# Local attention over 32 tokens: v as one product, eight transfers a unit, and one key order for every block

**Profile.** How to read it: one execution, slowest core, us unless ns; L and a number is a source line. 1 busy time by engine, 2 the same in 40 slices (tenths; PEclk the granted TensorE clock), 3 DMA queues, 4 the chain that set the end, 5 groups by cost and what they waited for, 6 DMA issues and landing times. The chain is left out here.

```text
span 5461.5 us, 198836 instructions
## 1 busy us (share of the span) xinstructions
PE 4916.6 (90%) x79698; PEld 3224.2 (59%) x79698; DVE 3683.0 (67%) x5907; ACT 3530.5 (65%) x7836; POOL 2977.3 (55%) x3701
## 2 busy tenths in 40 slices
PE   3888879998999989998999899998999878798998
PEld 1333357774777557774777567764777534575675
DVE  2777758873887467864888378755877344793883
ACT  3566658873888558873888378864887333673673
POOL 0000058871888368863888188844887000781880
PEclk7899989998999999999999999999999988999998
DMA  2100021110111111111111011110111100110111
GB/s 88 37 26 25 8 67 39 40 38 25 38 39 39 31 31 39 39 31 31 40 39 40 27 34 40 39 39 23 39 39 38 38 1 27 38 35 19 31 35 39
DMA packets 166650, 192.40 MB, mean 35 GB/s; under 512 B 49711, under 2 KB 119244, under 8 KB 164172
## 3 DMA queue, kind: packets, MB, share of 16 engines
q1 hardware_dynamic: 165708, 179.41, 12.2%
HBM read 44.87 MB, written 8.39 MB: 10 GB/s over the span
## 5 line engine op out<-in xcount | busy, mean ns | idle before, releaser
L795 POOL TENSOR_TENSOR arena<-arena 128x1024 f32<-128x1024 f32 x384 | 904.8, 2356 | 17.6 <-DVE arena L729 5.3
L548 PE MATMUL psum<-arena 128*128 128x512 f32 x1536 | 768.5, 624 | 115.5 <-DVE arena L729 55.9
L801 POOL TENSOR_TENSOR arena<-arena,att_rinv 128x1024 f32<-128x1024 f32 x384 | 730.5, 1902 | 56.8 <-POOL arena L795 2.6
L713 ACT ACTIVATE arena<-psum 64x256 f32<-64x256 f32 x1536 | 581.2, 378 | 263.8 <-PE psum L626 248.7
L439 POOL TENSOR_TENSOR arena<-arena,att_scale_qk 128x352 f32<-128x352 f32 x80 | 71.1, 928 | 1228.6 <-PEq L2128 598.9
L737 DVE TENSOR_REDUCE att_ssq<-arena 128x16 f32<-128x1024 f32 x384 | 464.4, 1209 | 138.6 <-ACT arena L659 138.6
L755 DVE TENSOR_REDUCE att_den<-arena 128x8 f32<-128x512 f32 x384 | 263.5, 686 | 432.9 <-ACT arena L690 432.9
L635 PEld LDWEIGHTS psum<-arena 128*128 128x128 f32 x3072 | 410.5, 196 | 190.1 <-issue 175.1
L729 DVE TENSOR_TENSOR arena<-psum,arena 128x512 f32<-128x512 f32 x768 | 490.9, 681 | 0.0
L342 PE MATMUL psum<-hn,ffn_w 128*114 (+3 forms) x972 | 452.5, 617 | 32.4 <-ACT L360 32.4
L548 PEld LDWEIGHTS psum<-arena 128*128 128x128 f32 x1536 | 269.4, 195 | 358.2 <-issue 290.5
(11 more groups left out here) (206 smaller groups left out, 10316.6 us busy)
## 6 DMA issues: line engine op xcount, KB each, us to landing
arena<-arena SPq DMA_DIRECT2D x768, 64.0 KB, 2.0
arena<-arena SPq DMA_DIRECT2D x1536, 32.0 KB, 1.9
arena<-arena SPq DMA_DIRECT2D x128, 128.0 KB, 2.3
arena<-parts SPq DMA_DIRECT2D x384, 32.0 KB
arena<-in_L_wqkv SPq DMA_DIRECT2D x7, 1536.0 KB, 7.2
xres<-xa SPq DMA_DIRECT2D x32, 256.0 KB, 2.3
parts<-arena SPq DMA_DIRECT2D x16, 384.0 KB, 2.9
arena<-in_L_wo SPq DMA_DIRECT2D x7, 512.0 KB, 7.2
```

The source lines that it names most:

```text
L548: mm = nc.tensor.matmul(ps[:, side, :], s.h[:, tile % NT, :], att.wqkv[:, at:at + GW], start=True, stop=True, skip_group_check=True)
L713: ins = nc.scalar.activation(dst, src, ACT.Copy)
L795: nc.gpsimd.tensor_tensor(flat(s.qkr[:, n % 2, :, :]), flat(s.cos[:, :, :]), flat(s.sin[:, :, :]), ALU.add).then_inc(s.s_rotated, 1)
L801: nc.gpsimd.tensor_tensor(qk, qk, s.rinv[:, :].unsqueeze(2).to_broadcast([P, 2 * GH, HD]), ALU.mult).then_inc(s.s_normalised, 1)
```

**Timings so far.**

| what | value |
|---|---|
| time, median of 3 runs | 5457.94 us (5451.3 to 5461.81) |
| the profiled execution's own time | 5463.28 us |
| its span | 5461.5 us |
| mean granted TensorE clock | 0.947 |
| PE busy | 4916.6 us (90%) |
| VectorE (DVE) busy | 3683.0 us (67%) |
| ScalarE (ACT) busy | 3530.5 us (65%) |
| GpSimd (POOL) busy | 2977.3 us (55%) |
| in the attention, stretch 1500 to 1600 us: PE, DVE, ACT, POOL busy | 99.59, 79.63, 82.84, 85.95 us of 100 |
| the same stretch: granted clock, DMA share | 1.00, 0.15 |

**Computes.**

```python
HEADS, DIM_HEAD, WINDOW, DEPTH = 16, 64, 32, 6      # x is 4 x 1024 x 128

def local_attention(q, k, v):
    w, nw = WINDOW, n // WINDOW
    bq, bk, bv = (t.reshape(b, h, nw, w, d) for t in (q, k, v))
    def look(t):
        p = jnp.pad(t, ((0, 0), (0, 0), (1, 0), (0, 0), (0, 0)))
        return jnp.concatenate([p[:, :, :nw], p[:, :, 1:]], axis=3)
    bk2, bv2 = look(bk), look(bv)
    mask = (it < jb) | (it > jb + w) | (jb == -1)
    sim = jnp.einsum('bhwie,bhwje->bhwij', bq, bk2) * 8.0
    attn = jax.nn.softmax(jnp.where(mask, -jnp.finfo(sim.dtype).max, sim), -1)
    return jnp.einsum('bhwij,bhwje->bhwie', attn, bv2).reshape(b, h, n, d)
```

**Patch.**

- k: a group has nine key places of 128 columns in a row, the eight blocks of two tiles behind a copy of the last block of the tile before them. A unit's k is copied out of PSUM by one instruction of 512 columns in place of two of 256, and in units of odd tiles another, of 128 columns, fills the place in front.
- scores: each query block takes the two places "prior, own", whatever its parity; the mask follows.
- v: one product of the whole 128x128 tile with 512 columns, in place of four of 128x64 with 256 columns.
- values: odd blocks take v from the copied tile where it stands in the half that they need, and from `vt`, a turned copy made by DMA, where not; even blocks take it from `vs`.
- DMAs: eight a unit in place of six (two of 64 rows into `vt`, two of 64 rows into `vs`, four of 32 rows into `vs`), with three buffers in place of two.

```diff
+    KEYS = (1 + NT * P // W) * P
-        self.kt, top = m.carve(top, [P, 3 * 1024])
-        self.vt, top = m.carve(top, [P, self.U, 2, 4, HD])
-        self.vs, top = m.carve(top, [P, 2, 2, 4, HD])
+        self.kt, top = m.carve(top, [P, self.G * self.KEYS + P])
+        self.vn, top = m.carve(top, [P, self.U, 2, 4, HD])
+        self.vt, top = m.carve(top, [P, 3, 4, HD])
+        self.vs, top = m.carve(top, [P, 3, 2, 4, HD])
...
         def k_place(tile, g, block):
-            b = (tile * NB + block) % (NT * NB)
-            return 1024 * g + 512 * (b % 2) + 128 * (b // 2)
+            return s.KEYS * g + P * (1 + (tile * NB + block) % (NT * NB))
...
             for c in range(4):
                 for b in range(NB):
-                    even, odd = (b, b - 1) if b % 2 == 0 else (b - 1, b)
-                    at, to = k_place(tile, g, even), k_place(tile, g, odd)
-                    step = to - at
+                    at = k_place(tile, g, b) - P + 32 * c
...
-                        keys = s.kt[rows, at + 32 * c:at + 32 * c + 2 * step].rearrange("p (s x) -> p s x", s=2)[:, :, 0:32]
+                        keys = s.kt[rows, at:at + 2 * P].rearrange("p (s x) -> p s x", s=2)[:, :, 0:32]
...
             done(pe, s.s_v_copied, n - 1)
-            for b in range(2):
-                for p in range(2):
-                    at = (2 * G + g) * GW + p * GW // 2
-                    mm = nc.tensor.matmul(ps[HD * p:HD * (p + 1), 2, b * GW // 2:(b + 1) * GW // 2], s.h[:, tile % NT, HD * b:HD * (b + 1)],
-                                          att.wqkv[:, at:at + GW // 2], start=True, stop=True, skip_group_check=True)
-            mm.then_inc(s.s_v_projected, 1)
+            at = (2 * G + g) * GW
+            nc.tensor.matmul(p_v, s.h[:, tile % NT, :], att.wqkv[:, at:at + GW], start=True, stop=True,
+                             skip_group_check=True).then_inc(s.s_v_projected, 1)
...
-                        v = s.vt[rows, n % U, b // 2, c, :] if b % 2 else s.vs[rows, n % 2, b // 2, c, :]
+                        if b % 2:
+                            v = s.vn[rows, n % U, p, c, :] if b // 2 == p else s.vt[rows, n % 3, c, :]
+                        else:
+                            v = s.vs[rows, n % 3, b // 2, c, :]
...
-            src = p_kt.rearrange("p (c i s t) -> p c i s t", c=4, i=2, s=2)
-            for slot in range(2):
-                at = k_place(tile, g, slot)
-                ins = nc.scalar.activation(s.kt[:, at:at + 256].rearrange("p (i c t) -> p c i t", i=2, c=4), src[:, :, :, slot, :], ACT.Copy)
+            src = p_kt.rearrange("p (c b t) -> p c b t", c=4, b=NB)
+            at = k_place(tile, g, 0)
+            if tile % NT == NT - 1:
+                last = s.kt[:, s.KEYS * g:s.KEYS * g + P].rearrange("p (c t) -> p c t", c=4)
+                nc.scalar.activation(last, src[:, :, NB - 1, :], ACT.Copy)
+            ins = nc.scalar.activation(s.kt[:, at:at + GW].rearrange("p (b c t) -> p c b t", b=NB, c=4), src, ACT.Copy)
...
-            done(sp, s.s_values_weighted, n - 2)
+            done(sp, s.s_values_weighted, n - 3)
+            signal = s.s_v_shifted[n % 3]
             for p in range(2):
-                first, second = slice(HD * p, HD * p + 32), slice(HD * p + 32, HD * (p + 1))
-                sp.dma_start(s.vs[first, k % 2, :, :, :], s.vt[first, k, :, :, :]).then_inc(s.s_v_shifted[k % 2], 16)
-                sp.dma_start(s.vs[second, k % 2, 1, :, :], s.vt[second, k, 0, :, :]).then_inc(s.s_v_shifted[k % 2], 16)
-                sp.dma_start(s.vs[second, k % 2, 0, :, :], s.vt[second, before, 1, :, :]).then_inc(s.s_v_shifted[k % 2], 16)
+                both, prior, own = (slice(HD * p + lo, HD * p + hi) for lo, hi in ((0, HD), (0, 32), (32, HD)))
+                other = HD * (1 - p)
+                sp.dma_start(s.vt[both, n % 3, :, :], s.vn[other:other + HD, k, p, :, :]).then_inc(signal, 16)
+                sp.dma_start(s.vs[both, n % 3, 1, :, :], s.vn[32:P - 32, k, p, :, :]).then_inc(signal, 16)
+                sp.dma_start(s.vs[own, n % 3, 0, :, :], s.vn[0:32, k, p, :, :]).then_inc(signal, 16)
+                sp.dma_start(s.vs[prior, n % 3, 0, :, :], s.vn[P - 32:P, before, p, :, :]).then_inc(signal, 16)
```

More of the change, by code:

```diff
@@ L499, in __init__ @@
         self.s_v_copied = sem("band_v_copied")
-        self.s_v_shifted = [sem(f"band_v_shifted{i}") for i in range(2)]
+        self.s_v_shifted = [sem(f"band_v_shifted{i}") for i in range(3)]
         self.s_values_weighted = sem("band_values_weighted")
@@ L510, in phase @@
         H2 = HD // 2
-        SHIFTS = 16 * 6
+        SHIFTS = 16 * 8
         ps = m.psum
@@ L531, in shifted @@
             if n >= 0:
-                eng.wait_ge(s.s_v_shifted[n % 2], SHIFTS * (n // 2 + 1))
+                eng.wait_ge(s.s_v_shifted[n % 3], SHIFTS * (n // 3 + 1))
         def k_place(tile, g, block):
-            b = (tile * NB + block) % (NT * NB)
-            return 1024 * g + 512 * (b % 2) + 128 * (b // 2)
+            return s.KEYS * g + P * (1 + (tile * NB + block) % (NT * NB))
         def pe_qk(pe, n):
@@ L699, in act_v @@
             done(act, s.s_v_projected, n)
+            shifted(act, n - G)
             done(act, s.s_values_weighted, n - U)
-            shifted(act, n - G)
-            nc.scalar.activation(s.vt[:, n % U, :, :, :].rearrange("p b c d -> p (b c d)"), p_v, ACT.Copy).then_inc(s.s_v_copied, 1)
+            nc.scalar.activation(s.vn[:, n % U, :, :, :].rearrange("p b c d -> p (b c d)"), p_v, ACT.Copy).then_inc(s.s_v_copied, 1)
         def act_out(act, n):
@@ L832, in _ @@
                     sp_shift(sp, n)
-                shifted(sp, UNITS - 2)
-                shifted(sp, UNITS - 1)
+                for n in range(UNITS - 3, UNITS):
+                    shifted(sp, n)
             @block.tensor
@@ L1985, in shape_constants @@
             b, k = i // 32, np.arange(HD)
-            own = (k[None, :] // 32) == (b[:, None] % 2)
+            own = (k[None, :] // 32) == 1 + 0 * b[:, None]
             after_query, before_window = k[None, :] % 32 > i[:, None] % 32, k[None, :] % 32 < i[:, None] % 32
             prior[:, :, :] = np.where(np.where(own, after_query, before_window), MASKED, 0)[:, None, :]
-            prior[0:32, [0, TILES], 32:64] = OFF
+            prior[0:32, [0, TILES], 0:32] = OFF
         else:
@@ L2136, in _ @@
                         nc.vector.memset(band.kt[:, :], 0.0)
-                        nc.vector.memset(band.vt[:, :, :, :, :], 0.0)
+                        nc.vector.memset(band.vn[:, :, :, :, :], 0.0)
                     else:
```

**Predicted.** A chain through ScalarE and VectorE, not TensorE, paces every second unit. Per four units -0.28 (v product), -0.06 and +0.23 (k copies) give -0.11 us, times 96 -11 us; lower clock some microseconds more: 5444 us, range 5402 to 5468.

**After the run.** Faster: a run takes 0.59% less time than it did.

The kernel took 5426.39 us (median of 5 runs, 5418.25 to 5433.84) against 5457.97 us for the kernel before (5 runs): a ratio of 0.9941, 95% interval 0.9928 to 0.9955, or 31.6 us less. The profiled execution of after took 5418.25 us, its span 5416.5 us, at a mean granted clock of 0.950 (before: 0.947).

The account below looks back on a forecast made before the run.

Parts of the forecast that it names:

- The closed chain: Attention, every second unit: scores, ScalarE copies, exponential, VectorE sums and rotation, next q and k product set the pace, not TensorE.
- The v product, once in two units: TensorE's v product: one whole product about 0.94 us against 1.08 for four halves, saving 0.14 us a pair of units.
- The k copies: ScalarE's k copies on the chain: a unit of an even tile gains 0.06 us, one of an odd tile loses 0.23.
- the eight transfers ... stay off the path: SyncE's transfers take about 5.2 of a unit's 7.3 us, are used three units later, so add no time.
- The lower clock: Where the granted clock falls, TensorE alone sets the pace; each unit gains the full 0.14 us, some microseconds more.
- The strongest way to slower: Whole v product saves nothing, only k copies count: +0.17 us for four units, +16 us, 5474; slower by over 0.2%: 0.16.

**Why the prediction was right in its direction and half as large as the gain.**

The kernel took 5426.4 us where 5444 was forecast and 5458 measured before; the range, 5402 to 5468, held it. The forecast fall was 14 us, the measured one 31.6.

**The main cause.** Two parts of the change made the gain. The v product as one 128x128 product: with it alone put back into halves, the kernel took 5451.4 us, 25.0 more. And the third buffer for the shifted v, with which SyncE's wait moved from the values of two units back to three: on the kernel before, that alone gave 5440.5 us, 18.1 less than the 5458.6 measured beside it; and with that wait alone put back in the kernel after, it took 5448.0 us, 21.6 more. The key part alone, on the kernel before, came to 5461.1 us, no difference that can be told. From these times, product, buffer and keys would make 40 us of 31.6. Inside a layer they add up: over units 8 to 55 of the third layer the mean unit fell by 0.054 us with the buffer alone, rose by 0.057 with the halves put back and by 0.017 with the keys alone, which makes 0.094 against the 0.091 measured (7.368 to 7.277). So the eight transfers' layout is worth nothing that can be told there, by 0.003 us a unit about 1 us in 384, an estimate. Whether the 8 us that remain lie in the first and last units of a layer or in the spread of the runs (5418 to 5434 for the kernel after) was not settled.

**The closed chain: right.** The prediction said that not TensorE's sum but a chain sets the pace in every second unit: scores, the copies of ScalarE, exponential, VectorE's sums and rotation, then the q and k product. With the two ScalarE copies that stage the next tile moved off this chain and TensorE's work the same, the kernel took 5372.1 us, 54.3 less than the kernel after, and the unit fell from 7.28 to 7.11 us. That is more than the whole change brought, and the stretch in question had shown TensorE 99% busy.

**The v product, once in two units: right in kind, 0.14 us a little too large.** Half of 1.88 us for two whole products, set against 1.08 for the halves, gave 0.14; from start to start the product fell by 0.053 us and the turning behind it by 0.058, together 0.111. Half products put back in the kernel after brought both back (1.015 and 1.156 us). The page "TensorE: Matmul & The Clock Gate" of the Trainium skill, "Part 2: What happens when you issue a matmul", says that weight loads can be pulled ahead of running matmuls; by that the turning's gain would be a load taken early, and the traces agree. Before, the first load for the turning began at 1504.29, with the turning at 1504.30; after, it began at 1506.95, 0.37 us ahead of the turning at 1507.32:

```profile
1504.29 0.86 PEld L559 LDWEIGHTS psum<-ident,arena 128*128 128x128 f32 x8 [0.38 <-issue]
1504.30 1.10 PE L559 MATMUL psum<-ident,arena 128*128 128x128 f32 x8
...
1506.95 0.14 PEld L560 LDWEIGHTS psum<-ident,arena 128*128 128x128 f32 x1 [0.30 <-POOL arena L801]
1507.32 0.80 PEld L560 LDWEIGHTS psum<-ident,arena 128*128 128x128 f32 x7 [0.22 <-issue]
```

The first two lines are of before, the others of after. For four units the v part gave 0.22 us where 0.28 stood in the sum.

**The k copies: mechanism right, size wrong.** The sum had +0.23 us for an odd tile, with 0.29 for the copy of 128 columns by its length. Its neighbours run into it:

```profile
1502.76 0.27 ACT L684 ACTIVATE arena<-psum 128x128 f32<-128x128 f32 x1
1502.91 0.61 ACT L685 ACTIVATE arena<-psum 128x512 f32<-128x512 f32 x1
```

It is 0.27 us long and holds up the next by 0.15. The stretch from the q copy to the exponential grew by 0.105 us in odd tiles, which have this copy, and shrank by 0.064 in even ones, which have not: +0.04 for four units, not +0.17. With the copy left out, and so with wrong keys for some blocks, the kernel after took 5404.5 us, 21.9 less; in its trace four units lose 0.18 us. The page "ScalarE: Activation LUTs" of the Trainium skill, "What ACT_TABLE_LOAD costs", gives 186 ns plus 0.833 a column and an overlap of about 93 ns of instructions in a row; the estimate by it is 293 - 93 = 200 ns, between the 0.15 from start to start and the 0.27 of length.

**The step that failed: "the eight transfers ... stay off the path".** As data they do; the values never wait for them. But when they are issued matters. Before, a unit's transfers began right behind the values, and a later one of the run was issued as the scores ended; the q copy, which waits only for the scores, began 0.28 us behind the start of TensorE's next step in most units, and 0.17 in the rest. With the third buffer they begin at the end of the v copy, 4.7 us sooner, and the delay is 0.17 in nearly all; with the old wait put back it was 0.28 again in the mean. The q copy stands on the chain once in two units: 0.09 us a pair, 0.18 for four, 17 us in all. This term was missing from the sum, and it is the larger part of the miss. The k copies' 0.13 us for four units makes 12 us more in the same direction, and v's 0.06 makes 6 in the other, so errors partly cancelled in the forecast.

**The lower clock: next to nothing.** The forecast allowed some microseconds for units where the granted clock falls. In units 8 to 55 of all six layers it was 1.00 in both kernels. By the clock rows of the two traces it stood at 0.5, the lower of its two levels (1.2 of 2.4 GHz), only near a layer's start and end, for some 19 us of a layer's 497 before and 16 of 490 after. That is under three units a layer, and at the forecast's 0.14 us each, 2.5 us in all at most, an estimate.

Put together for four units, -0.22 for v, -0.18 for the q copy and +0.04 for the keys make -0.36 of the measured -0.369 us; the prediction had -0.28 and +0.17.

**The strongest way to slower: did not come.** It held that the half products overlap so well that the whole one saves nothing; with the halves alone put back, 25 us came back.

**What to carry to other kernels.**

An engine at 99% busy can still be paced by another: follow the chain until it closes and count how often it crosses the changed step, then check by moving a small step of another engine off it. Take the cost of a short instruction from start to start, not from its length, and a changed matmul's together with that of the step behind it. The time at which transfers are issued is itself a quantity on the path where a chain turns on a signal between engines; a buffer more, which no engine waited for, was worth 18 us here.

**What the runs showed of the hardware that was not expected.**

A signal between two engines came 0.1 us later when a transfer had just been issued. The 288 units 8 to 55 of all six layers were sorted by the last transfer issued ahead of TensorE's step behind the scores. In the kernel before, the q copy began on average 0.28 us behind that step in 221 units with that issue 0.15 to 0.5 us ahead, and 0.17 in the 67 others. With the old wait put back in the kernel after, it was 0.30 in 226 units with the issue 0.1 to 0.4 us ahead, and 0.19 in the 62 others. The step's own start did not move (0.77 to 0.80 us behind the scores' start in all kernels). VectorE's maxima (L744) wait for the same signal, and they came late with the q copy: in the kernel before, where VectorE too stood waiting, 0.23 us behind the step in 118 units with a late q copy and 0.11 in 26 units without. So what came late was the signal, at both engines, and not ScalarE's reading of it.

It is not the nearness of any issue alone. With the third buffer alone, 274 units had the first transfer of their run issued 0.1 to 0.4 us ahead, 39 of them 0.2 us or more, and the mean delay was 0.17 in either group. The late units had a third to fifth transfer of a run there. So the sorting points to an issue while earlier transfers of the run are under way. What in them holds up the signal (descriptors, data writes, their own semaphores) no run here separates. The page "Perfetto Trace Analysis" of the Trainium skill, "Tensor Engine Instruction (MATMUL, LD_WEIGHTS)", says that a matmul's end in the profile is computed, and that its semaphore update follows once PSUM has acknowledged the writes; that agrees with a delay that shows in no row of TensorE, only in the waits before L675 and L744.
